# Key tiles loaded in pieces from the end of the gate stage, second thresholds made inside the first product group, masks spread, last two column blocks computed together

## The edit

- Ten of the sixteen quarter tiles of keys (columns 0 to 2560 of each quarter) are loaded at the fourth tile from the end of the gate stage. The rest follows at the end of the stage. The second round's tiles are loaded in quarters too.
- The second round's threshold matmul and the copy of its result move from before the last up tile and the groups into the first group. The third difference of inputs moves behind the first sums of weights.
- The first 32 masks are made at every 15/8 of a step in place of 3/2.
- In stage W the last two column blocks alternate by token tile. Their last six weight slices have a buffer of their own (`wlast`), and from token tile 3 on their residual tiles are read into places whose output has been stored.

```diff
-W2P = [(0, 6), (6, 6), (12, 6), (18, 4)]
+W2P = [(0, 8), (8, 8), (16, 6)]
+LB = 6
+QC = I // 4
+EC = 2560
+TOK_PARTS = [5, 5, 5, 4]
...
-    for b in range(HB):
-        for t in range(TT):
-            unit(("W", b, t), t)
+    w_order = [(b, t) for b in range(LB) for t in range(TT)] + [(LB, 0), (LB, 1), (LB + 1, 0), (LB + 1, 1)]
+    w_order += [(b, t) for t in range(2, TT) for b in (LB, LB + 1)]
+    w_idx = {x: k for k, x in enumerate(w_order)}
+    for k, (b, t) in enumerate(w_order):
+        unit(("W", b, t), k % 8)
...
+        def place(b, t):
+            if b < LB:
+                return held[b * TT + t]
+            return r2k[:, 6 + 2 * t + b - LB, :] if t < 3 else held[(b - LB) * TT + t - 3]
...
-        MASK_AT = {64 * s + 6 * s + (3 * m) // 2: 32 * s + m for s in range(2) for m in range(32)}
+        MASK_AT = {(15 * m) // 8: m for m in range(32)}
+        MASK_AT.update({64 + 6 + (3 * m) // 2: 32 + m for m in range(32)})
...
         def tensor_program(h):
...
                 if n == 40:
                     threshold_mm(0)
-                if n == NU - 1:
-                    threshold_mm(1)
...
-                    if g == 0 and m == "m5":
-                        h.wait_ge(v_xq, 12)
-                    if g == 0 and m == "m7":
-                        h.wait_ge(v_xq, 16)
+                    if g == 0 and m in ("m5", "m6", "m7", "m4"):
+                        h.wait_ge(v_xq, dict(m5=4, m6=8, m7=12, m4=16)[m])
...
                     mm.then_inc(p_unit, 1)
+                    if g == 0 and m == "m6":
+                        threshold_mm(1)
...
-                block_mm(("W",), True, b, W2P, ("W", b), hf_tile, lambda t: None)
+                block_mm(("W",), False, b, W2P, ("W", b), hf_tile, lambda t: None)
+
+            for b, t in w_order[LB * TT:]:
+                u = at[("W", b, t)]
+                free_bank(h, u)
+                for k in range(JF):
+                    p = k // 8
+                    w = p_at[("W", b, min(p, 1))]
+                    if p < 2:
+                        if k % 8 == 0:
+                            h.wait_ge(d_w[ring(w)], w_landed(w))
+                        panel = wring[:, ring(w), k % 8 * N:(k % 8 + 1) * N]
+                    else:
+                        if k == 16:
+                            h.wait_ge(d_wl[b - LB], 16)
+                        panel = wlast[:, b - LB, (k - 16) * N:(k - 15) * N]
+                    mm = h.matmul(bank(u)[:], hf[:, k, t * 128:(t + 1) * 128], panel,
+                                  start=(k == 0), stop=(k == JF - 1))
+                mm.then_inc(p_unit, 1)
...
         def scalar_program(h):
+            def load_part(r, i, q, a=0, b=QC):
+                t = 4 * r + i
+                h.dma_start(tok[:, i, q * QC + a:q * QC + b], ktok[t * 128:(t + 1) * 128, q * QC + a:q * QC + b]
+                            ).then_inc(d_tok[i], 16)
+
+            def load_rest(i, nq):
+                h.dma_start(tok[:, i, 0:nq * QC].rearrange("p (q c) -> p q c", q=nq)[:, :, EC:QC],
+                            ktok[i * 128:(i + 1) * 128, 0:nq * QC].rearrange("p (q c) -> p q c", q=nq)[:, :, EC:QC]
+                            ).then_inc(d_tok[i], 16)
 
             for it in range(IT):
+                if it == IT - 4:
+                    h.wait_ge(d_kt[0], 64 * 5)
+                    h.wait_ge(d_kt[1], 64 * 5)
+                    for i, nq in enumerate([4, 4, 2]):
+                        for q in range(nq):
+                            load_part(0, i, q, 0, EC)
...
             h.wait_ge(d_kt[0], 64 * ((IT + 7) // 8 - (IT + 7) // 16))
             h.wait_ge(d_kt[1], 64 * ((IT + 7) // 16))
-            for i in range(4):
-                load_tile(0, i)
+            for i, nq in enumerate([4, 4, 2, 0]):
+                if nq:
+                    load_rest(i, nq)
+                for q in range(nq, 4):
+                    load_part(0, i, q)
...
-                        load_tile(1, 2 * g)
-                        load_tile(1, 2 * g + 1)
-
+                        for i in (2 * g, 2 * g + 1):
+                            for q in range(4):
+                                load_part(1, i, q)
+
+            h.wait_ge(v_rt, 2)
...
         def vector_program(h):
...
-            for c in range(4):
-                h.wait_ge(v_xq, 4 + c + 1)
-                h.tensor_tensor(xq[:, 2, 4 * c:4 * c + 4, :], x_slice(1, c, 0), xq[:, 1, 4 * c:4 * c + 4, :],
-                                op=ALU.subtract).then_inc(v_xq, 1)
-            thresholds(1)
-            h.wait_ge(v_tbc, 2)
             h.wait_ge(p_unit, at[("U", NU - 1, 1)] + 1)
             weight_sum(0, "S1")
             weight_sum(0, "S2")
...
+            for c in range(4):
+                h.tensor_tensor(xq[:, 2, 4 * c:4 * c + 4, :], x_slice(1, c, 0), xq[:, 1, 4 * c:4 * c + 4, :],
+                                op=ALU.subtract).then_inc(v_xq, 1)
...
                 weight_sum(g, "S4")
+                if g == 0:
+                    thresholds(1)
+                    h.wait_ge(v_tbc, 2)
                 keep_mask(g, 0)
...
         def gpsimd_program(h):
...
-                    if x == ("W", 0, 3):
+                    if x == ("W", 1, 0):
                         for t in range(IT - 4, IT):
                             load_q(t)
+                    if x == ("W", 3, 0):
+                        h.wait_ge(v_hf, len(folds) - 2)
+                        h.wait_ge(a_hf, 2)
+                        for i in range(2):
+                            h.dma_start(wlast[:, i, :].rearrange("p (k c) -> p k c", c=N),
+                                        w2[LB + i, :, 16:JF, :]).then_inc(d_wl[i], 16)
+
+            for i in range(4):
+                h.wait_ge(d_ro[i], 16 * (N_D // 4))
+            for t in range(3, TT):
+                h.wait_ge(d_away[t - 3], 32)
+                if t >= 5:
+                    h.wait_ge(v_r2, w_idx[(HB - 1, t - 2)] + 1)
+                for b in (LB, LB + 1):
+                    h.dma_start(place(b, t), rscr[t * 128:(t + 1) * 128, b * N:(b + 1) * N]).then_inc(d_rl[t % 2], 16)
...
         def sync_program(h):
...
-                    h.dma_start(out[t * 128:(t + 1) * 128, i * N:(i + 1) * N], place[i * TT + t]).then_inc(d_out, 16)
+                    h.dma_start(out[t * 128:(t + 1) * 128, i * N:(i + 1) * N], place(i, t)).then_inc(
+                        d_away[t] if t < TT - 3 and i < 2 else d_out, 16)
```

More of the change, by code:

```diff
@@ L143, in build_program @@
                  for p in range((SEGS[s][1] + PIECE - 1) // PIECE)]
-              + [("W", b, p) for b in range(HB) for p in range(len(W2P))])
+              + [("W", b, p) for b in range(LB) for p in range(len(W2P))]
+              + [("W", b, p) for b in (LB, LB + 1) for p in range(2)])
     p_at = {x: k for k, x in enumerate(panels)}
@@ L148, in build_program @@
                                    and not (x[1] == 2 and x[2] == HB - 1))
-             or (x[0] == "W" and x[2] < len(W2P) - 1 and x[1] < HB - 1)]
+             or (x[0] == "W" and x[2] < len(W2P) - 1 and x[1] < LB)]
     i_at = {x: k for k, x in enumerate(inner)}
@@ L253, in build_program @@
                 ftmp = sb(st2, "ftmp", [128, 2, N], F32)
-            r2k = sb(st, "r2k", [128, 19, N], F32)
+            r2k = sb(st, "r2k", [128, 12, N], F32)
+            wlast = sb(st, "wlast", [128, 2, 6 * N], BF16)
         sb(es, "region_k", [128, 4 * I], BF16)
         wring = sb(es, "wring", [128, 4, KC * 128], BF16)
-        r2w = wring.bitcast(F32)
         wslot = wring[:].rearrange("p w (h c) -> p (w h) c", h=2)
@@ L309, in pa_tile @@
             return pa[:, k, :] if k < NK else pa2[:, k - NK, :]
[L311 to L315, removed]
+        held = ([r2x[:, i, :] for i in range(4, 16)] + [r2s[:, i, :] for i in range(10)]
+                + [r2x[:, i, :] for i in range(4)] + [r2x[:, i, :] for i in range(16, 32)]
+                + [r2k[:, i, :] for i in range(6)])
+        EARLY = 22
+        def place(b, t):
+            if b < LB:
+                return held[b * TT + t]
+            return r2k[:, 6 + 2 * t + b - LB, :] if t < 3 else held[(b - LB) * TT + t - 3]
         banks = [es.enter_context(nc.psum_tensor(f"bank{i}", [128, N], F32)) for i in range(8)]
@@ L342, in build_program @@
         d_out = sig("d_out")
+        d_away = [sig(f"d_away{i}") for i in range(TT - 3)]
+        d_rl = [sig(f"d_rl{i}") for i in range(2)]
+        d_wl = [sig(f"d_wl{i}") for i in range(2)]
         g_iota = sig("g_iota")
@@ L415, in drained @@
                 return v_h, q_at[x[1:]] + 1
-            return v_r2, x[1] * TT + x[2] + 1
+            return v_r2, w_idx[x[1:]] + 1
         before = []
@@ L630, in fold_last @@
                     h.matmul(to, fold[:, 1, :], xa2sb[:, a:b], start=False, stop=True).then_inc(p_fold, 1)
-            for b in range(HB):
+            for b in range(LB):
                 def hf_tile(k, t):
@@ L639, in hf_tile @@
                             h.wait_ge(a_hf, t // 4 + 1)
```

(46 more changed lines are left out.)

## The program it belongs to

```python
# x: (8192 tokens, 4096); w_gate, w_up: (11008, 4096); w_down: (4096, 11008)
s = silu(x @ w_gate.T)
_, idx = top_k(-abs(s), 11008 // 2)        # the smaller half of each token's row ...
s[rows, idx] = 0                           # ... is set to zero
x = layernorm(x + (s * (x @ w_up.T)) @ w_down.T)
# the second layer: wq tiled four times along the input, plus a rank-2 term
def q(x, wq, A, B):
    return x @ tile(wq, (1, 4)).T + (x @ A.T @ B.T) * 0.5
x = layernorm(x + q(silu(q(x, w1q, a1, b1)) * q(x, w3q, a3, b3), w2q, a2, b2))
```

## Baseline

| | before |
|---|---|
| time, median of 3 runs | 4854.85 us (4625.97 to 5083.97) |
| profiled execution, its own time | 4627.42 us |
| its span | 4625.8 us (cores: 4608.8 to 4625.8) |
| mean granted TensorE clock | 0.991 to 0.992 of full speed |
| PE busy | 4511.8 us (98%) |
| DVE busy | 1859.7 us (40%) |
| ACT busy | 1128.6 us (24%) |
| chain that ended last | PE 81%, DVE 11%, DMA 5%, issue 2% |

### Its profile

One profiled execution on the slowest core, in us unless ns is written; L12 is line 12 of the kernel. 1 busy time (PEld: TensorE's weight loads), 2 busy tenths in 40 slices (PEclk: granted clock), 3 DMA queues, 4 the chain that ended last, 5 costly groups with the idle time before them and its releaser, 6 DMA issues.

```text
span 4625.8 us, 56041 instructions; the slowest of 8 cores (4608.8 to 4625.8 us)
## 1 busy us (share of the span) xinstructions
PE 4511.8 (98%) x21094; PEld 2018.9 (44%) x21094; DVE 1859.7 (40%) x2826; ACT 1128.6 (24%) x1091; POOL 223.7 (5%) x418
## 2 busy tenths in 40 slices
PE   6999999999989999998999999999999999999997
PEld 2444444444434444443444444444444444444443
DVE  0111111111169978998653212222666533332113
ACT  1111111111178858883000000000111211111213
POOL 1000000000000000000000000000000000000000
PEclk9999999999999999999999999999999999999999
DMA  9766666666765575554669978888888455555546
GB/s 154 143 135 129 135 133 131 137 129 133 166 173 121 116 181 131 115 118 103 127 132 243 240 191 206 203 188 170 182 185 184 121 81 78 79 81 92 137 76 196
DMA packets 258714, 667.87 MB, mean 144 GB/s; under 512 B 27536, under 2 KB 72592, under 8 KB 228496
## 3 DMA queue, kind: packets, MB, share of 16 engines
q0 software_dynamic: 65616, 352.79, 46.8%
q1 hardware_dynamic: 164032, 238.61, 16.9%
q10 hardware_dynamic: 28800, 72.89, 4.3%
HBM read 865.43 MB, written 151.52 MB: 220 GB/s over the span
## 4 chain that ended last, share of the span: by engine, by line
PE 81%; DVE 11%; DMA 5%; issue 2%; another core or an unknown queue 1%; ACT 0%; DVEq 0%; SPq 0%; POOL 0%; ACTq 0%; POOLq 0%
PE bank L515 29%; PE bank L452 24%; DVE jd L819 8%; PE bank L474 7%; PE bank L591 7%; PE bank L595 6%; PE bank L499 6%; DMA rin<-xn 2%; DMA tok<-ktok 1%; DMA xtb<-xT 1%; DMA qscr<-qo 1%; PE bank L437 1%; DVE qo L921 1%; PE bank L577 1%
## 5 line engine op out<-in xcount | busy, mean ns | idle before, releaser
L452 PE MATMUL bank<-xtb,wring 128*128 128x512 bf16 x5248 | 1132.9, 379 | 0.0
L474 PE MATMUL bank<-xtb,wring 128*128 128x512 bf16 x4096 | 890.3, 381 | 21.4 <-DVE qo L921 21.4
L452 PEld LDWEIGHTS bank<-xtb,wring 128*128 128x128 bf16 x5248 | 513.5, 98 | 619.2
L687 ACT ACTIVATE ja<-tok,thr 128x6272 int8<-128x6272 f16 x120 | 662.7, 5523 | 214.5 <-DVE thr L843 90.8
L819 DVE TENSOR_SCALAR_CACHE_REDUCE jd<-tok,thr 128x4736 uint8<-128x4736 f16 x120 | 616.8, 5140 | 39.1 <-DMA tok<-ktok 38.9
L474 PEld LDWEIGHTS bank<-xtb,wring 128*128 128x128 bf16 x4096 | 401.9, 98 | 510.7 <-issue 31.7
L802 DVE CAST sst<-gs 128x512 bf16<-128x512 f32 x172 | 74.7, 434 | 979.4 <-ACT gs L658 979.2
L515 PE MATMUL bank<-wring,pc 128*128 128x512 bf16 x2048 | 445.1, 380 | 0.4 <-DMA wring<-wd 0.4
L515 PE MATMUL bank<-wring,pb 128*128 128x512 bf16 x2048 | 442.2, 379 | 0.0
L710 ACT ACTIVATE ajunk<-ro 128x512 bf16<-128x512 f32 x64 | 40.3, 630 | 1177.6 <-DVE ro L1068 1176.7
L595 PE MATMUL bank<-xf,qring 128*128 128x512 bf16 x1376 | 325.1, 379 | 1.5 <-DVE hb L1166 1.5
(11 more groups left out here) (144 smaller groups left out, 2393.0 us busy)
## 6 DMA issues: line engine op xcount, KB each, us to landing
wring<-wg POOLq DMA_DIRECT2D x82, 1024.0 KB, 11.0
wring<-wd POOLq DMA_DIRECT2D x80, 1024.0 KB, 11.6
wring<-wu POOLq DMA_DIRECT2D x64, 1024.0 KB, 8.3
qring<-w POOLq DMA_DIRECT2D x86, 576.0 KB, 6.5
rscr<-ro ACTq DMA_DIRECT2D x192, 256.0 KB, 8.4
rin<-rscr SPq DMA_DIRECT2D x128, 256.0 KB, 9.0
wring<-wu POOLq DMA_DIRECT2D x44, 512.0 KB, 6.6
sscr<-sst SPq DMA_DIRECT2D x86, 256.0 KB, 10.5
```

Source lines behind the costliest of these rows:

```text
L452: mm = h.matmul(bank(u)[:], wring[:, ring(w), kc * 128:(kc + 1) * 128], xtb[:, kc, hf_ * N:(hf_ + 1) * N], start=(kc == 0), stop=(kc == KC ...
L474: mm = h.matmul(bank(u)[:], wring[:, ring(w), kc * 128:(kc + 1) * 128], xtb[:, kc, hf_ * N:(hf_ + 1) * N], start=(kc == 0), stop=(kc == KC ...
L687: h.activation(ja[:], tok[:, i, CD:], AF.Sign, bias=thr[:, i:i + 1], scale=-1.0, accum_out=cnta[:, i:i + 1]).then_inc(a_cnt, 1)
```

## A guess before measuring

TensorE was taken to set the pace, so only its idle time and the drain behind its last matmul could be won: 14 + 14 + 3 + 5 + 11 = 47 us off 4626 gives 4579 us, between 4560 and 4622.

## Timing with the edit

Faster: a run takes 1.1% less time than it did.

| | before | changed |
|---|---|---|
| undisturbed executions | 4624.78, 4625.97 us | 4570.19, 4570.33, 4576.96 us |
| ratio, with 95% interval | | 0.9886 [0.9857, 0.9914] |
| median of four timed runs | 4740.41 us | 4653.28 us |
| span of the profiled execution | 4625.8 us (core 3) | 4575.3 us (core 0) |
| mean granted clock, by core | 0.991 to 0.992 | 0.995 to 0.997 |

The account below looks back on a forecast made before the run.

Parts of the forecast that it names:

- the loading of the keys: Up stage: loading ten of sixteen quarter tiles before the gate stage ends removes two of three TensorE waits, 14 us.
- the first weight sum: Before the products: making this sum ahead of other VectorE work removes TensorE's wait of 4.4 us.
- The last wait, at the second reload: Up stage, second reload of the key tiles: TensorE's third wait, about 7 us, stays since as many bytes move.
- Thresholds: Second threshold row: moving its product into the first group removes TensorE's wait of 9.3 us.
- Masks: Down stage: spreading the masks removes about half of a TensorE wait of 7.0 us, counted as 3 us.
- The end: After TensorE's last matmul: VectorE's lag of 9 us goes, and 2 us of output backlog; 11 us in all.
- The slow matmuls behind a wait: Matmuls after TensorE's long waits run slower; removing waits gains 2 us more per long gap, 5 us over all.
- The feared side: Early key loads and late residual reloads compete with the weights and hold TensorE for 60 us, giving 4640 us.

## Looking back

### Where the prediction failed, and where it held

The forecast was 4579 us between 4560 and 4622, a gain of 47 us. The undisturbed executions took 4570.2 to 4577.0 us, a gain of 53 us (ratio 0.9886 [0.9857, 0.9914]). Direction and total held; the terms did not all hold. The step that failed by most is the loading of the keys: the prediction removed two waits, 14 us, and kept a third as if it did not depend on them, where the part is worth 29 us. The step whose mechanism was wrong is the first weight sum: its wait of 4.4 us was to go, and on four of eight cores it is 5.5 to 7.2 us. That the total came within 6 us is in part luck. On a second chip the changed kernel with the masks at their old places took 60 us less than the kernel before, 13 more than the forecast.

The main cause of the gain is the early loading of the keys. With all of them loaded after the gate stage again, the kernel took 4602.8 and 4606.3 us. The base on the same chip is the changed kernel with only the masks at their old places, 4574.0 and 4577.2 us: 29 us less. The reordered last two column blocks give 19 us (4592.0 to 4598.3 us without them), and the threshold product in the first group 11 us (4585.0 to 4590.2). 29 + 19 + 11 is 59 us; the kernel before took 60 us more than the base on that chip (4635.4 for 4575.6, means). So the parts add up, to within the 3 to 7 us by which the executions of one kernel differ.

- **Keys: right mechanism, term too small.** The prediction took the early loads to remove two of three waits, 14 us. On the slowest core the waits in the up stage did go from 21.4 to 7.4 us. But undoing this part cost 29 us. It missed that a VectorE late after the first load is late at the second reload too: with the loads late again it issued that reload at 1684.6 to 1690.8 us in place of 1652.6 to 1663.6, and TensorE waited 22.8 us in five places on the slowest core, 10.1 of them at the second reload. The slower matmuls behind the waits, four times 1.8 us, come on top. The up stage then took 911 to 917 us; with the early loads it takes 885 to 887 on seven cores of eight.
- **The last wait, at the second reload: half right.** It was to stay at 7 us, because as many bytes are moved as before. It stayed at 7.4 on the core that decides, was 2 us on two others and absent on five. That core is chance too: with only the masks put back, no core waited there for more than 1.0 us, and the kernel took 4574.0 us. Leaving the second load out took the wait away on every core read and brought 4563.6 to 4566.4 us. Loading it by 4 transfers in place of 16 changed nothing (4572.7 to 4574.8): VectorE waited 36.8 us for the gate tiles instead of 39.3 for keys.
- **Thresholds and first weight sum: one wait went, the other step failed.** Moving the threshold product behind the first products and the sum ahead of other work was to remove 9.3 + 4.4 us. The 9.3 us went. The 4.4 us became 5.5: putting the sum ahead of other work helps only where VectorE is on time. With the threshold matmul waiting for VectorE no longer, TensorE runs on to the next thing that VectorE owes it. The wait had moved rather than gone, on four cores of eight; the other four lost both. Taking the second reload out removed it.
- **Masks: not shown.** Half of a wait of 7.0 us in the down stage, 3 us, was counted. Only the slowest core of the trace before had that wait, so the first down segment shrank by 9.8 us in a comparison of slowest cores, but that core was only 3.0 us slower than the next, and no more than this could be won there. With the masks at their old places the time stayed at 4574.0 and 4577.2 us; 3 us and nothing cannot be told apart by these executions. A wait of one core in one trace was read as a cost of the kernel.
- **The end: right mechanism, mis-sized.** 11 us were counted, 9 for VectorE's lag behind TensorE's last matmul and 2 for the backlog of stored outputs. The lag fell from 9.2 to 0.1 us. The stores' drain fell by 4.2 us (9.1 to 4.9), and the last stage itself by 3.0, which the prediction had not counted: 16 us between the traces. With the old order put back alone the time rose by 19 us: there the stores took 12.6 us from the last ScalarE operation to the end.
- **The slow matmuls behind a wait** were put at 5 us over all, 2 for a long gap, and measured 1.7 to 1.9 us each. After waits of 2.5 to 7.4 us the next 32 matmuls took 8.75 to 8.93 us in place of 7.07; behind one of 3.8 us they took 7.07. Behind a wait of 10.2 us in the trace before, weight loads followed each other every 0.43 us in place of 0.22, and the granted clock there, core 3 from 1329 us on (us, width, busy time of PE, PEld, DVE, ACT, POOL, clock, DMA share, GB/s), was the lower of the two levels, 1.2 GHz (0.50), and within the next 7 us the upper, 2.4 GHz (0.96 in the mean):

```profile
1329.00:1333.00 4.00, 4.00 (x10) 1.39 (x10) 4.00 (x1) 3.91 (x3) 0.00 (x0) 0.50 0.01 2
1333.00:1340.00 7.00, 7.00 (x32) 3.12 (x31) 6.65 (x6) 6.91 (x3) 0.00 (x0) 0.96 0.24 75
```

The Trainium skill, "TensorE: Matmul & The Clock Gate", section "What's actually happening", says that idling puts the array at half clock until it has been busy again; the trace agrees.
- **The feared side**, 60 us of waiting for weights because the early key loads and the late residual reloads compete with them, did not come. The only PE wait for weights on the slowest core after the first panels is 2.0 us, in the third down segment (over the whole trace 0.8 to 3.5 us by core, 0.4 to 6.1 before).

### What to carry to other kernels

Where an engine is behind, removing the wait that shows can move the wait to the next thing it owes; look for what makes it late, here 11 MB of loads into full transfer engines, and ask where it stands at the next such burst. Before a wait is put into the sum, see on how many cores it stands: one that a single core has is worth no more than that core is slower than the next (3.0 us here, for a wait of 7.0). At the end of a kernel, interleave the last two pieces of work when the engine behind TensorE needs longer for one piece than TensorE does (5.25 us against 4.75 here), and count the stores' backlog with it.

### What was not expected of the hardware

- Issuing transfers can hold the issuing engine for long: on the slowest core of the changed kernel, the 16 transfers of 688 KB took ScalarE from 1662.2 to 1702.3 us, a single one up to 14.9 us, while the transfer engines were full, and 21 to 40 us by core; 4 transfers of 2752 KB took 14.2 us in the kernel before. It cost nothing: with 4 transfers again ScalarE was held 14 us, and the kernel took 4572.7 to 4574.8 us.
- In the trace of the changed kernel, eight cores with the same program fell into two sets: the issue of the last loads of the first round began at 1248 to 1252 us on cores 1, 3, 4 and 7 and at 1257 to 1260 on the others, and the four late ones had the waits. Without the second reload two cores that were as late, 1260.5 and 1262.0 us, had none. Which cores are late changes from run to run; what makes them late stays open.
